# Graph attention and mixture layer: a third layer in split precision, node scores on GpSimd, and a reordered prologue

## The chip, the cores and the metric

One Trainium2 chip, all 8 of its cores, one launch. Every core has 128 rows of the 1024 nodes of each of 8 batches and writes their outputs. The metric is the device time of the slowest core in microseconds (us). TensorE is the matmul engine, VectorE, ScalarE and GpSimd compute elementwise, SyncE issues the transfers. Each engine takes its instructions in the order of its program and waits on semaphores.

## The reference, cut to what matters

```python
def _L0_gnn_ref(x, adj_matrix, W, a):            # x is the layer norm of the input, [8, 1024, 128]
    h = jnp.einsum('bnd,od->bno', x, W)
    a_left, a_right = (a[0, :D], a[0, D:])
    e = (h @ a_left)[:, :, None] + (h @ a_right)[:, None, :]
    e = jnp.where(e > 0, e, LEAKY_SLOPE * e)
    e = jnp.where(adj_matrix == 0, NEG_INF, e)
    alpha = jax.nn.softmax(e, axis=-1)
    return jnp.einsum('bij,bjd->bid', alpha, h)

def _L0_ffn_ref(x, ...):                         # 8 experts, 128 wide; x is again a layer norm
    feat = jnp.mean(x, axis=0)
    w = jax.nn.softmax(feat @ Wr + br, axis=-1)
    h = jnp.einsum('bfd,edh->bfeh', x, W1) + b1
    h = jax.nn.relu(_bn(h, g1, be1, m1, v1))
    h = jnp.einsum('bfeh,ehk->bfek', h, W2) + b2
    h = jax.nn.relu(_bn(h, g2, be2, m2, v2))
    y = jnp.einsum('bfeh,ehd->bfed', h, Wo) + bo
    return jnp.einsum('bfed,fe->bfd', y, w)
x = x + _L0_gnn_ref(_layernorm(x), adj, ...)
x = x + _L0_ffn_ref(_layernorm(x), ...)
```

(The program returns the result of the second part with the residual added.)

## The kernel before

Each core loads the whole of `x` (per batch 1024 nodes by 128, 512 KB, in pairs of node tiles), its own 128 nodes of all batches (`own`, 512 KB), and its 128 rows of the adjacency (512 KB per batch as int32). The names: `smalls` holds W, a and the parameters; `w_raw` the three weights of the eight experts.

**Queue of transfers.** SyncE issues everything: smalls, the two halves of x of batch 0, adjacency 0, x 1, adjacency 1, `own`, x 2, adjacency 2, x 3, the weights, and then adjacency and x of the later batches as buffers come free (`load_x`, L283; `load_adj`, L290).

**Prologue.** VectorE centres W (`W_stats`, `W_mean`, `Wc`, L730 to L734), TensorE makes from it the vector for the node scores (`wr_b`) and that for the own scores (`Wc_views`), with `keep_warm` matmuls between (L840), whose results nobody reads. GpSimd makes the scales and shifts of the batch norms (`bn_s`, `bn_t`). The own rows of batches 3 to 7 are transposed (L995) as soon as `own` is there.

**Attention, one batch per step.** For batch b: VectorE takes the statistics of all nodes (`batch_stats`, L573; `batch_variance`, L581) and the raw node scores (`node_sums`, L586, a product with a sum; half of the tiles come from GpSimd's product `xw`, L340, and a reduction, L601). GpSimd takes a power (`rstd`, L349) and scales the nodes (`xs`, L356). VectorE multiplies raw score and rstd into `r_kept` (`node_scores`, L626) and makes the own score (`l_col`, L618). TensorE writes r_kept to all rows by eight transposes and adds the mask by two matmuls with `neg_ident` (`row_scores`, L834 and L837; the mask is made by ScalarE, `non_edges`, L426). ScalarE makes the part above zero (`rising`, L435), VectorE the score and its minimum (`scores`, L634), ScalarE the exponentials (L444); TensorE transposes them (L851), ScalarE copies them to SBUF (L419), TensorE attends (`attend`, L862), ScalarE copies the result (`attT`), TensorE projects it (L872), and VectorE adds the residual (L646). In the loop over s on TensorE, rows(s+1) stands ahead of the transposes of step s, and attend(s) behind them:

```python
if s + 1 < B: row_scores(s + 1)
if s >= 1: project(s - 1)
transpose_probs(s)
if s == 0: second_scales()
attend(s)
```

`second_scales` (L962) broadcasts the layer-2 scales by eight transposes, ScalarE copies them (`copy_s2`), and VectorE scales W2 by them (`weights_scaled`, L678, in step 7). ScalarE rounds W1 to its high part in step 6 (`weights_hi`, L484), and GpSimd makes its low part by subtraction in two halves (`weights_lo`, L365).

**Expert layers.** A unit k is one expert and one half of the 1024 tokens (512 columns). Layer 1 is three single-pass matmuls of fp32r parts (high by high, low by high, high by low; L918 to L920). Layer 2 and layer 3 are one fp32 matmul each, which the profile shows as two passes (L934, L939). ScalarE does relu1 between, VectorE's `gate` (L696) the relu and the routing weight. The third layers of units 0 to 13 accumulate in banks 6 and 7; the order of a tick is layer 1 of unit t, layer 3 of the units that `third_layer_in` names, layer 2 of unit t-1. The last unit is cut in quarters. The router (mean of the tokens, softmax over eight) lies between units 3 and 5.

## Time and profile before

| what | value |
|---|---|
| median of 3 runs | 111.26 us (110.56 to 111.45) |
| the profiled execution | 111.66 us |
| its span (slowest core, core 7) | 109.9 us |
| spans of the cores 0 to 7 | 109.5, 106.4, 107.6, 108.9, 108.6, 109.1, 109.4, 109.9 us |
| mean granted TensorE clock, cores 0 to 7 | 0.969, 1.000, 0.999, 0.953, 0.984, 0.969, 1.000, 0.984 |
| TensorE busy | 93.0 us (85%) |
| VectorE, ScalarE, GpSimd busy | 69.7, 61.7, 50.2 us |

The span goes from the first to the last instruction of a core; the time of an execution has some 1.8 us around it. The profile shows one execution. "Busy" is the time in which an engine has an instruction under way. The granted clock is 1 at 2.4 GHz and 0.5 at 1.2 GHz. A matmul record of fp32 data is one of two passes, so a count of 10 keep-warm records is five matmuls.

### The profile page before, as it was taken

The page shows a single profiled execution, that of the slowest core. Times are in us where ns is not written, and L with a number is a line of the kernel's source. Part 1 is how long each engine was busy: PE and PEld are TensorE (multiplying, and loading weights), DVE is VectorE, ACT ScalarE, POOL GpSimd, SP SyncE. Part 2 cuts the span into 40 slices and gives each one's busy share as a digit, 9 for nine tenths or more (in the row PEclk, how much of TensorE's full clock was granted, in tenths as well). Part 3 has the DMA queues.
Part 4 walks back from the last instruction along what each step waited for, and adds up shares of the span by engine and source line. Part 5 has one row for each costly group of instructions (what it writes and reads, how often), then busy time and mean ns, then how long its engine had stood idle before and what let it go on. Part 6 is the DMA issues. An engine that isn't in the chain of part 4 may idle for free.

```text
span 109.9 us, 1696 instructions; the slowest of 8 cores (106.4 to 109.9 us)
## 1 busy us (share of the span) xinstructions
PE 93.0 (85%) x524; PEld 70.6 (64%) x524; DVE 69.7 (63%) x236; ACT 61.7 (56%) x102; POOL 50.2 (46%) x51
## 2 busy tenths in 40 slices
PE   4952279989787779898997999999999999999980
PEld 4842179879676669696866776767555544555460
DVE  0279989896999999999747752343635503163370
ACT  4114652898659498795999645889621032322200
POOL 3719859989459796895944970200000000000000
PEclk9999985999999999999999999999999999999999
DMA  2599999999881480000000000000000000010002
GB/s 76 169 268 353 304 334 365 307 291 343 312 328 37 149 239 3 0 3 3 0 6 0 0 0 0 0 0 0 6 0 0 0 0 0 0 69 27 0 0 95
DMA packets 3320, 11.23 MB, mean 102 GB/s; under 512 B 368, under 2 KB 752, under 8 KB 3184
## 3 DMA queue, kind: packets, MB, share of 16 engines
q1 hardware_dynamic: 3312, 11.13, 31.1%
q8 instruction: 4, 0.07, 0.3%
q14 instruction: 4, 0.03, 0.1%
HBM read 10.61 MB, written 0.52 MB: 101 GB/s over the span
## 4 chain that ended last, share of the span: by engine, by line
PE 63%; DMA 10%; DVE 10%; issue 7%; ACT 3%; POOL 3%; SPq 2%; ACTq 0%; DVEq 0%
PE bank L934 12%; PE bank L939 11%; DMA own<-x_own 10%; PE bank L862 9%; PE bank L834 6%; PE bank L918 3%; PE bank L920 3%; PE bank L919 3%; PE bank L837 2%; PE bank L842 2%; DVE y_out L586 2%; ACT probsT L419 2%; PE bank L851 2%; POOL x_rstd L363 1%; PE bank L978 1%
## 5 line engine op out<-in xcount | busy, mean ns | idle before, releaser
L475 ACT ACTIVATE a<-bank,bn_t,bn_s 128x512 f32<-128x512 f32 x16 | 12.5, 780 | 18.2 <-PE bank L920 18.1
L862 PE MATMUL bank<-probsT,xs 128*128 128x128 f32 x128 | 16.1, 279 | 2.9 <-ACT probsT L419 2.9
L862 PEld LDWEIGHTS bank<-probsT,xs 128*128 128x128 f32 x128 | 15.0, 192 | 4.3 <-issue 4.2
L349 POOL TENSOR_TENSOR n_rstd<-n_var,minus_half 128x8 f32<-128x8 f32 x8 | 13.2, 1644 | 7.5 <-DVE n_var L581 7.4
L696 DVE SCALAR_TENSOR_TENSOR a_g<-bank,neg_t,route_b 128x512 f32<-128x512 f32 x9 | 6.8, 751 | 13.7 <-PE bank L934 10.9
L934 PE MATMUL bank<-a,w_raw 128*128 128x512 f32 x30 | 15.4, 595 | 0.0
L356 POOL TENSOR_TENSOR xs<-x_t,n_rstd 128x1024 f32<-128x1024 f32 x8 | 15.4, 1925 | 0.0
L435 ACT ACTIVATE slope_part<-bank,l_col 128x1024 f32<-128x1024 f32 x8 | 8.9, 1117 | 9.9 <-PE bank L837 9.8
L834 PE MATMUL bank<-ident,r_kept 128*128 128x128 f32 x64 | 9.3, 292 | 5.5 <-DVE r_kept L626 5.1
L939 PE MATMUL bank<-a_g,w_raw 128*128 128x512 f32 x28 | 13.6, 592 | 0.0
L573 DVE BATCH_NORM_STATS2 n_stats<-x_t 128x6 f32<-128x256 f32 x32 | 11.8, 413 | 2.7 <-DMA x_t<-x_pairs 2.5
L834 PEld LDWEIGHTS bank<-ident,r_kept 128*128 128x128 f32 x64 | 7.6, 147 | 6.4 <-DVE r_kept L626 5.8
L586 DVE CUSTOM_DVE_ANT_0 y_out<-x_t,wr_b 128x128 f32<-128x128 f32 x40 | 11.7, 326 | 0.0
L918 PE MATMUL bank<-xT_hi,w_hi 128*128 128x512 f32 x16 | 10.5, 655 | 0.8 <-POOL w_lo L367 0.8
L426 ACT ACTIVATE mask<-adj_t,big 128x1024 bf16<-128x1024 int32 x8 | 9.3, 1160 | 3.0 <-DMA adj_t<-adj 3.0
L634 DVE CUSTOM_DVE_ANT_0 score<-bank,slope_part 128x1024 f32<-128x1024 f32 x8 | 9.7, 1213 | 0.3 <-ACT slope_part L435 0.3
L444 ACT ACTIVATE probs<-score,neg_max 128x1024 f32<-128x1024 f32 x8 | 9.3, 1158 | 1.1 <-DVE neg_max L634 1.1
L340 POOL TENSOR_TENSOR xw<-x_t,wr_b 128x512 f32<-128x512 f32 x6 | 7.8, 1298 | 2.9 <-DMA x_t<-x_pairs 2.9
L419 ACT ACTIVATE probsT<-bank 128x512 f32<-128x512 f32 x16 | 8.6, 596 | 0.0
L851 PE MATMUL bank<-ident,probs 128*128 128x128 f32 x64 | 8.3, 273 | 0.0
L934 PEld LDWEIGHTS bank<-a,w_raw 128*128 128x128 f32 x30 | 5.4, 190 | 4.5 <-issue 3.4
L842 PE MATMUL bank<-ident 128*128 128x128 f32 x36 | 6.8, 362 | 1.6 <-POOL ident L328 1.6
(122 smaller groups left out, 157.9 us busy)
## 6 DMA issues: line engine op xcount, KB each, us to landing
adj_t<-adj SPq DMA_DIRECT2D x8, 512.0 KB, 9.0
x_t<-x_pairs SPq DMA_DIRECT2D x7, 512.0 KB, 9.2
w_raw<-weights SPq DMA_DIRECT2D x1, 1536.0 KB, 16.7
x_t<-x_pairs SPq DMA_DIRECT2D x2, 256.0 KB, 5.1
own<-x_own SPq DMA_DIRECT2D x1, 512.0 KB, 10.8
out_T<-y_out SPq DMA_DIRECT2D x1, 256.0 KB, 2.1
out_T<-y_out SPq DMA_DIRECT2D x2, 128.0 KB, 2.3
small<-smalls SPq DMA_DIRECT2D x1, 117.0 KB, 2.5
```

Of the source, the lines that this page charges most:

```text
L349: tt(n_rstd[:, b % 3], n_var[:, b % 2], minus_half[:, 0:T], ALU.pow).then_inc(n_rstd_ready, 1)
L356: tt(xs[:, b % XS_SLOTS].rearrange("p (t e) d -> p t e d", e=2), pair_view(x_t[:, b % X_SLOTS]), n_rstd[:, b % 3].rearrange("p (t e) -> p ...
L419: return nc.scalar.activation(dst, src, ACT.Copy)
L475: nc.scalar.activation(a1[:, k % A1_SLOTS], bank[:, k % 2], ACT.Relu, bias=bn_t[:, e:e + 1], scale=bn_s[:, e:e + 1]).then_inc(a1_ready, 1)
L573: last = v.bn_stats(n_stats[:, b % 2, t], x_t[:, b % X_SLOTS, t * 2 * D:(t + 1) * 2 * D])
L586: return v.tensor_tensor_reduce(products, pair_view(x_t[:, b % X_SLOTS])[:, t // 2, t % 2], weights, 1.0, 0.0, ALU.mult, ALU.add, out)
L834: mm(rb[:, t * P:(t + 1) * P], r_kept[:, b % 2, t:t + 1].to_broadcast([P, P]), ident[:], start=(t % 4 == 0), stop=False, is_transpose=True)
L851: last = nc.tensor.transpose(bank[:, 2 + h, t * P:(t + 1) * P], probs[:, b % 2, q * P:(q + 1) * P], ident[:])
L862: last = mm(attT_ps, xs[:, b % XS_SLOTS, t], probsT[:, b % 2, t * P:(t + 1) * P], start=(t == 0), stop=(t == T - 1))
L918: mm(bank[:, k % 2], w1_hi[:, cols], xT_hi[:, half(h)], start=True, stop=False)
L934: mm(bank[:, 2 + k % 2], w_raw[:, 1, e * P:(e + 1) * P], a1[:, k % A1_SLOTS], start=True, stop=True).then_inc(z2_ready, 1)
L939: mm(bank[:, 6 + h], w_raw[:, 2, e * P:(e + 1) * P], a2_g[:, k % G_SLOTS], start=False, stop=(k in (E - 1, LAST - 2))).then_inc(y_psum, 1)
```

## The change

1. **Node scores.** For batches 2 to 7 the product of raw score and rstd is made by GpSimd, between its `rstd` and its `scaled`; the factor KEEP goes into `wr_b` once. Batches 0 and 1 stay on VectorE.
2. **Prologue.** x of batch 0's first half is loaded ahead of smalls, x 1 ahead of adjacency 0, x 2 ahead of `own`. VectorE takes two statistics of batch 0 ahead of W's. `second_scales` and four more keep-warms stand ahead of rows(0), the copies of the scales ahead of mask 0. rows(0) waits for the mask only behind its transposes. The scores of batch 0 stand behind the own and node scores of batch 1.
3. **W1's high part** is made in two halves, the first ahead of rising(7), and in step 7 `weights_scaled` stands behind the residual.
4. **Third layer.** Units 6 to 13 use fp32r parts as layer 1 does: VectorE splits the gated values (`split`), VectorE and GpSimd split Wo once.

```diff
+            load_x(1)
             load_adj(0)
-            load_x(1)
             load_adj(1)
+            load_x(2)
             sp.dma_start(own[:], x_own).then_inc(own_loaded, 16)
-            load_x(2)
...
+            def node_scores(b):
+                pool.wait_ge(n_rstd_ready, b + 1)
+                pool.wait_ge(r_raw_ready, b + 1)
+                pool.wait_ge(rb_psum, b - 1)
+                tt(r_kept[:, b % 2], r_raw[:, b % 2], n_rstd[:, b % 3], ALU.mult).then_inc(r_ready, 1)
...
                 if b < B:
                     rstd(b)
+                    node_scores(b)
                 scaled(b - 1)
...
             rstd2(3)
+            pool.wait_ge(wo_hi_ready, 1)
+            await_xn2(pool, B - 1)
+            tt(wo_lo[:], w_raw[:, 2], wo_hi[:].bitcast(F32), ALU.subtract).then_inc(wo_lo_ready, 1)
...
+            def last_weights_hi():
+                dve.wait_ge(w_loaded, 16)
+                v.tensor_copy(wo_hi[:], w_raw[:, 2]).then_inc(wo_hi_ready, 1)
+
+            def split(k):
+                dve.wait_ge(gate_ready, k + 1)
+                if k >= EARLY + 2:
+                    dve.wait_ge(y_psum, k - 1)
+                v.tensor_copy(a2_hi[:, k % 2], a2_g[:, k % G_SLOTS]).then_inc(g_hi_ready, 1)
+                dve.wait_ge(g_hi_ready, k - EARLY + 1)
+                v.tensor_tensor(a2_lo[:, k % 2], a2_g[:, k % G_SLOTS], a2_hi[:, k % 2].bitcast(F32), ALU.subtract).then_inc(g_lo_ready, 1)
...
                 if s == B - 1:
-                    weights_scaled()
                     normalise(2)
                 residual(s - 1)
+                if s == B - 1:
+                    weights_scaled()
...
             tokens_lo(2)
+            last_weights_hi()
             residual(B - 1)
...
             for k in range(LAST):
                 gate(k)
+                if k in SPLIT:
+                    split(k)
...
+                if k not in SPLIT:
+                    pe.wait_ge(gate_ready, k + 1)
+                    mm(bank[:, 6 + h], w_raw[:, 2, cols], a2_g[:, k % G_SLOTS], start=False, stop=False).then_inc(y_psum, 1)
+                    return
+                pe.wait_ge(wo_lo_ready, 1)
+                pe.wait_ge(g_hi_ready, k - EARLY + 1)
+                mm(bank[:, 6 + h], wo_hi[:, cols], a2_hi[:, k % 2], start=False, stop=False)
+                mm(bank[:, 6 + h], wo_lo[:, cols], a2_hi[:, k % 2], start=False, stop=False)
+                pe.wait_ge(g_lo_ready, k - EARLY + 1)
+                mm(bank[:, 6 + h], wo_hi[:, cols], a2_lo[:, k % 2], start=False, stop=(k in (E - 1, LAST - 2))).then_inc(y_psum, 1)
```

`SPLIT` is `range(EARLY, LAST - 1)`, units 6 to 13.

How this moves instructions is seen best in the order of three queues. First TensorE in the prologue of the kernel before, from the six keep-warms (each row is a line of the kernel, the operation, output and inputs, and the count; L834 is a row-score transpose, L837 a mask matmul, L995 the transposes of `own`):

```order
L842 MATMUL bank<-ident 128x128 x6
L834 MATMUL bank<-ident,r_kept 128x128 x8
L837 MATMUL bank<-mask,neg_ident 128x512 x2
L995 MATMUL bank<-ident,own 128x128 x5
L842 MATMUL bank<-ident 128x128 x7
```

The same place in the changed kernel, whose lines are numbered anew (L1009 are the scale transposes, L866 and L872 rows(0), L1040 those of `own`):

```order
L877 MATMUL bank<-ident 128x128 x6
L1009 MATMUL bank<-ident,bn_s 128x128 x8
L877 MATMUL bank<-ident 128x128 x4
L866 MATMUL bank<-ident,r_kept 128x128 x8
L872 MATMUL bank<-mask,neg_ident 128x512 x2
L1040 MATMUL bank<-ident,own 128x128 x5
L877 MATMUL bank<-ident 128x128 x7
```

The eight scale transposes, which stood behind the first transposed probabilities, and four keep-warms now stand ahead of rows(0).

Second, GpSimd in one attention step of the kernel before (`xw` is the product for the raw scores, `n_rstd` the power, `xs` the scaled nodes):

```order
L340 TENSOR_TENSOR xw<-x_t,wr_b 128x512
L349 TENSOR_TENSOR n_rstd<-n_var,minus_half 128x8
L356 TENSOR_TENSOR xs<-x_t,n_rstd 128x1024
L340 TENSOR_TENSOR xw<-x_t,wr_b 128x512
L363 TENSOR_TENSOR x_rstd<-x_var,minus_half 128x2
```

and in the changed kernel:

```order
L350 TENSOR_TENSOR xw<-x_t,wr_b 128x512
L359 TENSOR_TENSOR n_rstd<-n_var,minus_half 128x8
L366 TENSOR_TENSOR r_kept<-r_raw,n_rstd 128x8
L373 TENSOR_TENSOR xs<-x_t,n_rstd 128x1024
L350 TENSOR_TENSOR xw<-x_t,wr_b 128x512
L380 TENSOR_TENSOR x_rstd<-x_var,minus_half 128x2
```

`r_kept` now stands ahead of `xs` on GpSimd and no longer stands on VectorE behind `l_col`.

Third, ScalarE in step 6 of the kernel before, from the exponentials (`slope_part` is rising(7), `probsT` the copies ahead of attend(6)):

```order
L444 ACTIVATE probs,row_sum<-score,neg_max 128x1024
L419 ACTIVATE attT<-bank 128x128
L435 ACTIVATE slope_part<-bank,l_col 128x1024
L419 ACTIVATE probsT<-bank 128x512 x2
L419 ACTIVATE w_hi<-w_raw 128x1024
L419 ACTIVATE xT_hi<-bank 128x256
```

and in the changed kernel:

```order
L465 ACTIVATE probs,row_sum<-score,neg_max 128x1024
L440 ACTIVATE attT<-bank 128x128
L440 ACTIVATE w_hi<-w_raw 128x512
L456 ACTIVATE slope_part<-bank,l_col 128x1024
L440 ACTIVATE probsT<-bank 128x512 x2
L440 ACTIVATE w_hi<-w_raw 128x512
L440 ACTIVATE xT_hi<-bank 128x256
```

Half of the rounding of W1 moved ahead of rising(7) and of the copies.

## Rows read from the trace of the kernel before

**Rows 1.** The page, part 1: busy us of each engine, share of the span, instructions.

```profile
PE 93.0 (85%) x524; PEld 70.6 (64%) x524; DVE 69.7 (63%) x236; ACT 61.7 (56%) x102; POOL 50.2 (46%) x51
```

**Rows 2.** Core 7, timeline to 22 us (start, duration, engine, operation); last a window.

```profile
1.60 2.50 PE L842 MATMUL bank<-ident 128*128 128x128 f32 x10 [1.60 <-POOL ident L328]
...
5.44 1.58 PE L842 MATMUL bank<-ident 128*128 128x128 f32 x12
...
6.16 1.53 DVE L573 BATCH_NORM_STATS2 n_stats<-x_t 128x6 f32<-128x256 f32 x4 [2.09 <-DMA x_t<-x_pairs]
...
14.39 0.77 PE L995 MATMUL bank<-ident,own 128*128 128x128 f32 x5 [2.61 <-DMA own<-x_own]
...
15.00 2.75 PE L842 MATMUL bank<-ident 128*128 128x128 f32 x14
...
15.67 1.41 DVE L573 BATCH_NORM_STATS2 n_stats<-x_t 128x6 f32<-128x256 f32 x4 [0.45 <-DMA x_t<-x_pairs]
...
17.54 1.70 PE L834 MATMUL bank<-ident,r_kept 128*128 128x128 f32 x8
...
21.68 1.10 ACT L419 ACTIVATE s_b<-bank 128x512 f32<-128x512 f32 x2
...
17.00:22.00 5.00, 4.96 (x35) 0.81 1.03 336
```

**Rows 3.** Core 7, timeline of TensorE from rows(2), and of one VectorE product.

```profile
23.91 1.06 PE L834 MATMUL bank<-ident,r_kept 128*128 128x128 f32 x8 [0.43 <-issue]
...
27.40 2.03 PE L862 MATMUL bank<-probsT,xs 128*128 128x128 f32 x16
...
30.68 1.09 PE L834 MATMUL bank<-ident,r_kept 128*128 128x128 f32 x8 [1.14 <-DVE r_kept L626]
...
33.99 2.02 PE L862 MATMUL bank<-probsT,xs 128*128 128x128 f32 x16 [0.69 <-ACT probsT L419]
...
35.72 1.05 DVE L626 SCALAR_TENSOR_TENSOR r_kept<-r_raw,n_rstd 128x8 f32<-128x8 f32 x1
...
36.82 1.09 PE L834 MATMUL bank<-ident,r_kept 128*128 128x128 f32 x8 [0.69 <-DVE r_kept L626]
...
54.38 1.09 PE L834 MATMUL bank<-ident,r_kept 128*128 128x128 f32 x8
```

**Rows 4.** Core 7, timeline of GpSimd: a product of 8 columns, and an `xw`.

```profile
5.31 0.20 POOL L379 TENSOR_TENSOR bn_s<-bn_s,small 128x8 f32<-128x8 f32 x1
...
35.45 1.29 POOL L340 TENSOR_TENSOR xw<-x_t,wr_b 128x512 f32<-128x512 f32 x1
```

**Rows 5.** Core 7: a window of TensorE, the chain of waits, and VectorE's scaling of W2.

```profile
57.83:64.78 6.95, 5.92 (x37) 1.00 0.00 0
...
58.17 0.95 ACT w_hi L419
...
59.20 1.27 POOL w_lo L367
60.47 1.65 POOL x_rstd L363
...
62.14 1.32 DVE xn L670
...
59.77 1.78 DVE L682 TENSOR_TENSOR w_raw<-w_raw,s_b 128x1024 f32<-128x1024 f32 x1
```

**Rows 6.** Core 7, chain of waits in a late tick: layer 1, layer 3, layer 2.

```profile
101.12 0.23 PE bank L919
...
101.58 0.86 PE bank L939 x2
102.44 0.86 PE bank L934 x2
```

**Rows 7.** Core 7, groups by form on VectorE (count, then busy us, mean ns).

```profile
L696 DVE SCALAR_TENSOR_TENSOR a_g<-bank,neg_t,route_b 128x512 f32<-128x512 f32 x9 | 6.8, 751 | 13.7 <-PE bank L934 10.9 <-PE bank L939 1.7 <-issue 1.1
...
L725 DVE TENSOR_TENSOR y_out<-bank,yc_T 128x512 f32<-128x512 f32 x2 | 1.4, 686 | 0.1
```

More of the change, by code:

```diff
@@ L136, in gat_moe @@
         a2_g = sb("a2_g", [P, G_SLOTS, HALF])
+        a2_hi = sb("a2_hi", [P, 2, HALF], F32R)
+        a2_lo = sb("a2_lo", [P, 2, HALF], F32R)
         y_out = sb("y_out", [P, TOK])
@@ L230, in gat_moe @@
         gate_ready = sem("gate_ready")
+        g_hi_ready = sem("g_hi_ready")
+        g_lo_ready = sem("g_lo_ready")
+        wo_hi_ready = sem("wo_hi_ready")
+        wo_lo_ready = sem("wo_lo_ready")
         y_psum = sem("y_psum")
@@ L274, in gat_moe @@
         last_y_ps = [bank[:, 4, 0:QUARTER], bank[:, 5, 0:QUARTER]]
+        SPLIT = range(EARLY, LAST - 1)
         def quarter(i):
@@ L365, in weights_lo @@
             def weights_lo(part):
-                pool.wait_ge(w_hi_ready, 1)
+                pool.wait_ge(w_hi_ready, part + 1)
                 tt(w1_lo[:, half(part)], w_raw[:, 0, half(part)], w1_hi[:, half(part)].bitcast(F32), ALU.subtract).then_inc(w_lo_ready, 1)
@@ L482, in relu2, with weights_hi @@
                 nc.scalar.activation(a2[:, k], bank[:, 2 + k % 2], ACT.Relu, bias=bn_t[:, E + e:E + e + 1]).then_inc(a2_ready, 1)
-            def weights_hi():
+            def weights_hi(part):
                 act.wait_ge(w_loaded, 16)
-                copy(w1_hi[:], w_raw[:, 0]).then_inc(w_hi_ready, 1)
+                copy(w1_hi[:, half(part)], w_raw[:, 0, half(part)]).then_inc(w_hi_ready, 1)
             def copy_s2(h):
@@ L492, in _ @@
             act.wait_ge(wr_psum, 1)
-            copy(wr_b[:], bank[:, 6, 0:D]).then_inc(wr_ready, 1)
+            nc.scalar.activation(wr_b[:], bank[:, 6, 0:D], ACT.Copy, scale=KEEP).then_inc(wr_ready, 1)
             act.wait_ge(Wc_psum, 1)
             copy(Wc_views[:], bank[:, 4, 0:2 * D + 1]).then_inc(Wc_ready, 1)
+            copy_s2(0)
+            copy_s2(1)
             act.wait_ge(consts, 3)
@@ L623, in node_scores @@
                 dve.wait_ge(r_raw_ready, b + 1)
-                if b >= 2:
-                    dve.wait_ge(rb_psum, b - 1)
-                v.scalar_tensor_tensor(r_kept[:, b % 2], r_raw[:, b % 2], KEEP, n_rstd[:, b % 3], ALU.mult,
-                                       ALU.mult).then_inc(r_ready, 1)
+                v.tensor_tensor(r_kept[:, b % 2], r_raw[:, b % 2], n_rstd[:, b % 3], ALU.mult).then_inc(r_ready, 1)
             def scores(b):
@@ L726, in output @@
                                 yc_T[:].unsqueeze(1).to_broadcast([P, HALF // P, P]), ALU.add).then_inc(done, 1)
+            batch_stats(0, range(TP // 2))
             dve.wait_ge(small_loaded, 16)
@@ L734, in _ @@
             v.tensor_scalar(Wc[:], W_sb, W_mean[:, 0:1], None, ALU.subtract).then_inc(W_step, 1)
-            batch_stats(0)
+            batch_stats(0, range(TP // 2, TP))
             batch_variance(0)
@@ L748, in _ @@
             node_sums(1, range(1, DVE_TILES[1]))
-            scores(0)
             own_sum(1)
-            node_sums_rest(1)
             own_score(1)
             node_scores(1)
+            scores(0)
             batch_stats(2)
```

33 lines of the change are left out of this document (16 added, 17 removed).

## The prediction, made before the changed kernel was run

> **What bounds the kernel now.** I read the page first, then the chain of waits, then the timeline of core 7 (the slowest) stage by stage, then the groups by form. The span is 109.9 us and TensorE is busy for 93.0 of them [rows 1]; no other engine that computes is over 63%. So the question in each stage is what TensorE waits for, and what of its own work can shrink. "Step s" below is one pass of the attention loop, and rows(b) is the group of eight row-score transposes and two mask matmuls of batch b.
>
> There are four stages. (1) To rows(1) at 17.54: TensorE waits for DMA. The transposes of `own` start at 14.39, when `own` has landed; then come the seven keep-warm matmuls (with one more in the records, 14 passes in 2.75) and rows(1) at 17.54 [rows 2]. (2) Steps 1 to 6: the starts of rows(2), (3) and (4) are 23.91, 30.68 and 36.82, and rows(3) and rows(4) wait 1.14 and 0.69 us for `r_kept` of VectorE [rows 3]. That is an 8-element multiply that takes 1.05 us at 35.72, because GpSimd's `xw` product runs from 35.45 to 36.74 beside it; the same product of 8 columns takes 0.20 alone [rows 3, 4]. Later steps have the same period (rows(7) starts at 54.38). (3) From attend(6) at 57.83 to attend(7) at 64.78 TensorE is busy for 5.92 of 6.95; the chain of waits runs through the high part of W1 on ScalarE, its low part and a power on GpSimd, and `xn` on VectorE [rows 5]. (4) From there to the end TensorE never stops: units of layer 1 (0.70), layer 3 (0.86), layer 2 (0.86) [rows 6].
>
> **Prologue.** Batch 1 moves ahead of adjacency 0, and `own` moves behind batch 2. Batch 2 landed at 15.67, 1.28 us after `own` at 14.39, and both are 512 KB; so I take 15.67 as the new landing of `own` and some 14.4 for batch 2 [rows 2]. TensorE's own transposes stand in its queue ahead of keep-warm and rows(1), so: 15.67 + 0.62 (transposes) + 14 passes. At full speed 12 passes took 1.58, at the start 10 passes took 2.50 [rows 2]; the first pace gives 1.7, the second 3.1. I take 2.0: rows(1) at 18.3, which is **+0.8**. Bounds: -0.9 if `own` lands as early as before, +1.8 if all passes are slow.
>
> The other arrivals must lie in front of that. Two bn_stats of batch 0 now precede W's statistics, and x's first half was waited for until 6.16 [rows 2]. It is now first in the queue, I take 5.5 to 6.2; W's centring is then ready at some 6.9 to 7.5 instead of 4.1. Behind it come four Wc matmuls, six keep-warms, eight scale transposes (moved here from step 0) and four more keep-warms, all of them ahead of rows(0): some 48 passes, 5 us at full and 10 at half speed. On ScalarE the two s2 copies (1.10 together [rows 2]) now wait for them ahead of mask 0. I get: scales done near 11.8, copies to 12.6, mask 0 to 13.8, rows(0) to 14.3, rising to 15.4, mask 1 to 16.6, `own` copy to 17.2, exponentials to 18.4. Rows(1) needs mask 1 and the scores of batch 0 (VectorE, some 16.9), so all fit under 18.3 by about 1 us. On VectorE scores(0) now also stands behind r_kept(1), which may meet GpSimd's `xw` and take over 1 us as at 35.72; that is in the 16.9.
>
> The Trainium skill, page "TensorE: Matmul & The Clock Gate" (part 1), says that an idle array falls back from 2.4 to 1.2 GHz. The trace agrees in kind: the granted clock of 17 to 22 us was 0.81 after the wait for `own` [rows 2]. By that page the longer gap ahead of Wc would make this work slow; what this does to the time is the first rival, from rows.
>
> **Steps 1 to 6.** r_kept of batches 2 to 7 leaves VectorE and goes to GpSimd between the power and the `xs` product, at 0.20 us [rows 4]. It needs r_raw of its batch, which VectorE finishes before the scores of the step before, so r_kept is ready before `score_ready` and rows(b) no longer waits behind an occupied port. GpSimd waits there for r_raw instead, and `xs` of the batch before is queued behind it: at most 1.5 us later, while its reader attends some 3 us later. What is late next is the loop TensorE-ScalarE-TensorE: rows(b+1), rising, copy of the transposed probabilities, attend(b), rows(b+2). The trace shows its length: from rows(3) at 30.68 to attend(2) at 33.99 is 3.31, and attend takes 2.02, plus 0.11 for x1's transpose: 5.44. With `own_rows` (rows(2) to attend(1), 23.91 to 27.40) it is 3.49 + 2.02 + 0.11 = 5.62 [rows 3]. In the steps with the shift matmuls it is 0.8 longer, which is the old period of 6.14.
> - rows(1) to rows(2): 6.37 before, 5.4 now (the second scales leave TensorE and 1.10 leaves ScalarE ahead of mask 2): **-1.0**.
> - rows(2) to rows(3): 6.77 before, 5.62 now: **-1.15**.
> - rows(3) to rows(4): 6.14 before, 5.44 now: **-0.7**.
> - rows(4) to rows(7): no change, those loops already have the length of the TensorE-ScalarE work.
> All three together lie between 0 (VectorE stays the bound) and -2.85. I take the whole.
>
> **Step 6 and 7.** The first half of w1_hi (some 0.5, half of the 0.95 of the whole [rows 5]) now stands on ScalarE between attT and rising(7), and ScalarE has no gap there: **+0.5** for attend(6). In return w1_lo's first half is made 2 to 3 us earlier, layer1(0) starts right behind attend(6), and rstd2 and `normalise(2)` no longer wait behind w_lo and the 1.78 us scaling of W2 (now behind residual). From attend(6) to attend(7) it was 6.95 with 5.92 busy, so at least 1.0 is waiting; the last matmul of each run of work counts some 0.16 longer as busy than the next one waits for it (that is how the end of a matmul is modelled), three times, so 1.5 is the most. I take **-1.25** (bounds 0 and -1.5) [rows 5].
>
> **Third layer.** Units 6 to 13, eight of them, take three single-pass matmuls of 0.23 instead of one of two passes of 0.43: 0.70 for 0.86 each [rows 6], 8 x 0.16 = **-1.3**. VectorE adds a copy and a subtraction per unit, 128x512 from SBUF. Nearest rows: the output addition of that shape 0.69, half of the W2 scaling 0.89 (under a busy GpSimd) [rows 5, 7]; the copy, with one input, lies between half of the first and the second. I take 0.6 and 0.69. With the gate's 0.75 [rows 7] that is 2.04 per unit, and TensorE's unit is now 0.70 + 0.70 + 0.86 = 2.26, so VectorE follows; layer3(k) stands 2.9 us behind layer2(k) in TensorE's queue. Unit 11 also carries the first output addition (0.69) and runs 0.5 late, within that slack. The copy of Wo (1024 columns, 0.6 to 1.8) lies in VectorE's 2.8 us wait ahead of residual(7); w_lo of Wo lies on GpSimd, which has nothing more to do.
>
> The Trainium skill, "GPSIMD Engine Reference" (8, key points), says that GpSimd shares its SBUF interfaces with VectorE, with contention for instructions in a two-port mode or with two SBUF inputs. The r_kept row agrees (1.05 for a product that takes 0.20 on GpSimd [rows 3, 4]). It speaks against the new w_lo of Wo, about 2.5 us on GpSimd beside the router's little VectorE operations; by it some of those would end up to 2 us late, and the sum would be 1 us higher.
>
> **Sum.** +0.8 - 1.0 - 1.15 - 0.7 + 0.5 - 1.25 - 1.3 = -4.1 on core 7. Another core may now be the slowest, and some waits that I don't see will stay: I take 0.5 off the gain, -3.6. The profiled execution took 111.66 (its span and 1.8 around it): 111.66 - 3.6 = 108.1. The median of the runs shown is 111.26, 0.4 lower.
>
> **Rivals.**
> - *The prologue runs at half speed.* For: 48 passes now stand behind a TensorE gap of some 3 us, and ScalarE's masks behind them. Against: keep-warms are there, and `own` gives 1 us of cover. At the slow pace the chain from Wc at 6.9 takes 10 us, then `own` transposes and keep-warm 4: rows(1) at 21.5 instead of 18.3, 108.1 + 3.2 = 111.3. Chance 0.09.
> - *VectorE stays the bound of the steps*, or GpSimd's new wait hands its delay on through `xs` and the next power. For: VectorE has 5 us of work in a step of 5.4. Then the 2.85 shrink to about 0.5: 108.1 + 2.3 = 110.4. Chance 0.12.
> - *Slower: the split starves TensorE.* If the copy and the subtraction take what GpSimd needs for that shape, 1.27 each [rows 5], a unit on VectorE is 3.3 instead of 2.41 on TensorE before; six units in a row lose 0.9 each and the 1.3 are gone: 108.1 + 1.3 + 5.3 = 114.7. It decides from a pair of 1.66 (tail no faster), and the whole kernel is slower from a pair of some 2.1. Against: VectorE's rows of such shapes are 0.69 to 0.89. Chance 0.05.
> - *The w_lo of Wo delays the router* by more than the 1.05 us that the route has in hand: 109. Chance 0.04.
>
> **Numbers.** Forecast 0.70: 108.1, its own range 106.7 to 109.4. From no change a measurement tells about 1%. Faster by over 1%: the forecast, the router case and two thirds of the second rival, 0.82. Within 1%: the first rival and the rest of the second, 0.12. Slower: 0.06. The range that leaves out no more than 2 in 10 is 106.4 to 110.2.
>
> **What would show it.** In the new timeline: `own` transposes near 15.7 and rows(1) near 18.3; rows(3) and rows(4) with no wait for r_kept, 5.4 apart; attend(6) to attend(7) in 5.7; three matmuls of 0.23 in the third layer without idle TensorE between 66 and 103; copy plus subtraction under 1.66. It is wrong if rows(1) starts past 20, if rows of step 2 to 4 stay 6.1 apart, or if TensorE waits for `a2_lo`.

## The result and the profile after

| | before | changed |
|---|---|---|
| median of 4 runs each | 111.36 us (110.56 to 112.85) | 108.24 us (107.3 to 110.2) |
| ratio | | 0.966, 95% interval 0.957 to 0.976 |
| the profiled execution | 111.66 us | 107.38 us |
| its slowest core | core 7, 109.9 us | core 3, 105.2 us |

The change is faster by 3.4%; 108.1 was forecast. The profiled execution, on which the forecast was built, went from 111.66 to 107.38, -4.3 for the -3.6 forecast. (Executions that were disturbed on one die are left out of the ratios, so a ratio can differ a little from that of the medians.) TensorE is busy for 1.5 us less than in [rows 1] in a span that is 4.7 us shorter, so most of the gain is waiting that went, not work. The page, part 1, and the granted clock of part 2:

```profile
PE 91.5 (87%) x540; PEld 73.2 (70%) x540; DVE 72.9 (69%) x247; ACT 61.5 (58%) x103; POOL 54.1 (51%) x58
...
PEclk9999999999999999999999999999999999999999
```

The cores differ by 2.7 us. Their spans and mean granted clocks, the quickest, the slowest and the one with the lowest clock:

```profile
core 2: 102.5 us, clock 1.000
core 3: 105.2 us, clock 0.998
...
core 6: 104.9 us, clock 0.984
```

**The prologue** of core 3, its timeline (start, duration, engine, operation, and in brackets the idle time ahead and what ended it), answers to [rows 2]:

```profile
7.00 0.80 PE L1027 MATMUL bank<-Wc,small 128*128 128x128 f32 x2 [2.90 <-DVE Wc L767]
...
11.21 1.74 PE L1009 MATMUL bank<-ident,bn_s 128*128 128x128 f32 x8
...
12.31 1.27 ACT L440 ACTIVATE s_b<-bank 128x512 f32<-128x512 f32 x2 [3.23 <-PE bank L1009]
...
16.54 1.23 DVE L653 CUSTOM_DVE_ANT_0 score<-bank,slope_part 128x1024 f32<-128x1024 f32 x1 [1.51 <-ACT slope_part L456]
...
17.40 0.77 PE L1040 MATMUL bank<-ident,own 128*128 128x128 f32 x5 [2.04 <-DMA own<-x_own]
...
18.00 1.73 PE L877 MATMUL bank<-ident 128*128 128x128 f32 x14
...
19.56 1.04 PE L866 MATMUL bank<-ident,r_kept 128*128 128x128 f32 x8
```

TensorE still waits for `own` (L1040), now 2.04 us, and it lands at 17.40 on this core. What is new lies behind the wait: the 14 keep-warm passes take 1.73, where they took 2.75 on core 7 before, and rows(1) follows without a wait.

**The steps** on core 7, timeline of TensorE, answer to [rows 3]. Before, rows(2), (3), (4) and (7) started at 23.91, 30.68, 36.82 and 54.38:

```profile
18.26 1.06 PE L866 MATMUL bank<-ident,r_kept 128*128 128x128 f32 x8
...
23.39 1.04 PE L866 MATMUL bank<-ident,r_kept 128*128 128x128 f32 x8
...
28.81 1.04 PE L866 MATMUL bank<-ident,r_kept 128*128 128x128 f32 x8
...
32.06 2.02 PE L897 MATMUL bank<-probsT,xs 128*128 128x128 f32 x16 [0.69 <-ACT probsT L440]
...
34.04 1.04 PE L866 MATMUL bank<-ident,r_kept 128*128 128x128 f32 x8
...
51.28 1.04 PE L866 MATMUL bank<-ident,r_kept 128*128 128x128 f32 x8
...
55.03 2.02 PE L897 MATMUL bank<-probsT,xs 128*128 128x128 f32 x16 [0.52 <-ACT probsT L440]
...
60.33 1.95 PE L897 MATMUL bank<-probsT,xs 128*128 128x128 f32 x16
```

rows(3), which waited 1.14 us for `r_kept`, and rows(4), which waited 0.69, have no wait any more, nor has any other rows(b). The wait that is left in a step is 0.69 for ScalarE's copy of the transposed probabilities, the loop that the prediction named as next. GpSimd's product, on core 3, and ahead of it VectorE's reduction that completes the raw scores:

```profile
26.94 0.68 DVE L623 TENSOR_REDUCE r_raw<-xw 128x4 f32<-128x512 f32 x1
...
27.75 0.20 POOL L366 TENSOR_TENSOR r_kept<-r_raw,n_rstd 128x8 f32<-128x8 f32 x1 [0.81 <-POOL n_rstd L359]
```

It takes 0.20 us, and rows(3) needs it only at 30.09. The bracket names `n_rstd`, GpSimd's own power, but that had ended at 26.95; the reduction ends at 26.94 + 0.68 = 27.62, so what GpSimd waits 0.81 us for is the raw scores.

**Step 6 to 7**, the window of TensorE from attend(6) to attend(7) on core 7, answers to [rows 5] (length, TensorE busy and instructions, then the other engines):

```profile
55.03:60.33 5.30, 5.30 (x38) 4.75 (x39) 3.96 (x10) 4.69 (x11) 4.30 (x6) 1.00 0.01 3
```

Before it was 5.92 busy in 6.95; now there is no idle time at all.

**The third layer**, the chain of waits on core 3 in a late tick, and VectorE's groups by form from 70 us on, answer to [rows 6, 7]:

```profile
97.44 0.23 PE bank L979
97.67 0.23 PE bank L980
97.90 0.23 PE bank L982
98.14 0.86 PE bank L968 x2
```

```profile
L715 DVE SCALAR_TENSOR_TENSOR a_g<-bank,neg_t,route_b 128x512 f32<-128x512 f32 x9 | 6.7, 749 | 2.6 <-PE bank L968 1.9 <-PE bank L975 0.5
L730 DVE TENSOR_TENSOR a_lo<-a_g,a_hi 128x512 fp32r<-128x512 f32 x8 | 5.5, 692 | 0.3
...
L728 DVE CAST a_hi<-a_g 128x512 fp32r<-128x512 f32 x8 | 3.4, 427 | 0.9 <-PE bank L982 0.7
```

Three passes of 0.23 make 0.70 for the 0.86 before, and VectorE pays 0.427 + 0.692 = 1.12 us for a split.

**Where the time went, term by term.** On core 7, which the prediction used, and on all eight cores of the two profiled executions (rows(b) and attend(b) are starts):

| stretch | core 7 before, after | change | forecast | all cores before | all cores after |
|---|---|---|---|---|---|
| landing of `own` | 14.39, 15.97 | +1.58 | +1.28 | 13.4 to 14.4, mean 13.81 | 14.7 to 17.4, mean 15.84 |
| `own` to rows(1) | 3.15, 2.29 | -0.86 | -0.5 | 2.2 to 5.2, mean 3.97 | 2.2 to 2.3, core 6 3.55; mean 2.37 |
| rows(1) | 17.54, 18.26 | +0.72 | +0.8 | mean 17.78 | mean 18.21 |
| rows(1) to (2) | 6.37, 5.13 | -1.24 | -1.0 | 5.75 to 6.43 | 5.11 to 5.36 |
| rows(2) to (3) | 6.77, 5.42 | -1.35 | -1.15 | 5.47 to 6.77 | 5.42 |
| rows(3) to (4) | 6.14, 5.23 | -0.91 | -0.7 | 5.90 to 6.14 | 5.23 |
| rows(4) to (7) | 17.56, 17.24 | -0.32 | 0 | 17.56 | 17.25 |
| rows(7) to attend(6) | 3.45, 3.75 | +0.30 | +0.5 | 3.44 | 3.75 |
| attend(6) to (7) | 6.95, 5.30 | -1.65 | -1.25 | 6.95 | 5.29 |
| attend(7) to the end | 45.12, 43.57 | -1.55 | -1.3 | 44.8 to 45.3 | 43.5 to 43.7 |

Core 7 gained 6.0 us where 4.1 were forecast, but it is no longer the slowest. Core 3 is, because `own` landed there 1.43 later than on core 7. From rows(2) on all cores run alike after the change, so what decides the slowest core is the landing of `own` and how fast TensorE gets from there through rows(1). That the same makes the spread from one execution to the next is likely, but only one execution of each series has a trace.

### The profile page after: what moved, and what is told of

Same layout as the page of the kernel before. It is cut to its first block, busy times and chain, and to the rows that moved or that the text cites. A ratio compares the mean times of both kernels' runs of the same rounds, so it can differ in the third digit from the quotient of the medians.

```text
span 105.2 us, 1763 instructions; the slowest of 8 cores (102.5 to 105.2 us)
## 1 busy us (share of the span) xinstructions
PE 91.5 (87%) x540; PEld 73.2 (70%) x540; DVE 72.9 (69%) x247; ACT 61.5 (58%) x103; POOL 54.1 (51%) x58
## 4 chain that ended last, share of the span: by engine, by line
PE 67%; DMA 12%; ACT 7%; issue 7%; SPq 3%; DVE 1%; ACTq 0%; DVEq 0%
PE bank L897 13%; DMA own<-x_own 12%; PE bank L968 12%; PE bank L866 5%; PE bank L975 5%; PE bank L952 4%; PE bank L954 4%; PE bank L953 4%; ACT probsT L440 3%; PE bank L872 3%; PE bank L982 2%; PE bank L979 2%; PE bank L980 2%; ACT slope_part L456 2%; PE bank L886 2%
## 5 line engine op out<-in xcount | busy, mean ns | idle before, releaser
L608 DVE CUSTOM_DVE_ANT_0 y_out<-x_t,wr_b 128x128 f32<-128x128 f32 x40 | 12.4, 345 | 0.3 <-ACT wr_b L514 0.3
L877 PE MATMUL bank<-ident 128*128 128x128 f32 x44 | 8.2, 355 | 1.6 <-POOL ident L338 1.6
L877 PEld LDWEIGHTS bank<-ident 128*128 128x128 f32 x44 | 7.5, 262 | 1.6 <-POOL ident L338 1.6
L866 PE MATMUL bank<-ident,r_kept 128*128 128x128 f32 x64 | 8.4, 274 | 0.0
L715 DVE SCALAR_TENSOR_TENSOR a_g<-a,neg_t,route_b 128x512 f32<-128x512 f32 x6 | 4.3, 749 | 5.0 <-PE bank L975 2.6
L886 PEld LDWEIGHTS bank<-ident,probs 128*128 128x128 f32 x64 | 7.3, 141 | 0.2
```

What stands on the lines that cost most here:

```text
L608: return v.tensor_tensor_reduce(products, pair_view(x_t[:, b % X_SLOTS])[:, t // 2, t % 2], weights, 1.0, 0.0, ALU.mult, ALU.add, out)
L866: mm(rb[:, t * P:(t + 1) * P], r_kept[:, b % 2, t:t + 1].to_broadcast([P, P]), ident[:], start=(t % 4 == 0), stop=False, is_transpose=True)
L877: mm(bank[:, 5, 0:P], ident[:], ident[:], start=True, stop=True)
L886: last = nc.tensor.transpose(bank[:, 2 + h, t * P:(t + 1) * P], probs[:, b % 2, q * P:(q + 1) * P], ident[:])
```

## The experiments

Each is the changed kernel with one edit. The ratios are to the kernel before, on the same chip. The intervals between rows and attends of the profiled execution hardly vary from core to core (0.02 us where nothing is said), so they tell parts of 0.3 us that the total can't. The changed kernel itself came out at 0.966 of the kernel before in the table above and, run again, at 0.955 (the mean of 106.08 and 106.82, the two executions that count, beside 111.45). So a ratio tells parts of the change down to about 1% only.

### The changed kernel again

> The changed kernel unaltered, as the yardstick of this series. Both theories: ratio to the kernel before 0.96 to 0.97, attend(6) to attend(7) in 5.3 us, a late tick of TensorE in 2.25 us.

Median 107.56 us (106.08 to 110.06), beside 111.48 of the kernel before. In the profiled execution the slowest core spans 104.7 us; `own` lands between 14.9 and 16.2 and rows(1) starts between 17.05 and 18.35. From rows(2) to attend(7), every interval is that of the table to 0.03. One core has slow keep-warms (2.54 for 1.73). So the intervals repeat, and the difference between the cores lies ahead of them.

### The split undone

```diff
-        SPLIT = range(EARLY, LAST - 1)
+        SPLIT = range(0)
...
-            last_weights_hi()
```

(and `wo_lo` on GpSimd is left out with it)

> The changed kernel with the third layer whole again for all units. Theory (TensorE's own work is the term): a late tick goes from 2.25 back to 2.41 us, the stretch from attend(7) to the end is 1.3 us longer, everything ahead of attend(7) stays, ratio to before 0.975 to 0.985. Rival (the split only trades TensorE's time for the wait on VectorE): the tail is less than 0.5 us longer, ratio unchanged.

From attend(7) to the end it is 44.75 to 45.3 us (median of the cores 44.8), where the changed kernel has 43.5, and everything ahead is unchanged: the split is worth 1.3 us, as forecast. The median is 108.78, 1.2 above the changed kernel of the same comparison; ratio 0.967 (0.961 to 0.972), where the changed kernel has 0.955 beside it. The ratio is below the 0.975 to 0.985 expected, because the changed kernel itself was quicker in this comparison; the difference between the two is as expected.

### A split that costs more

```diff
                 v.tensor_tensor(a2_lo[:, k % 2], ...)
+                for i in range(2):
+                    if k > EARLY: dve.wait_ge(extra, 2 * (k - EARLY) - 1 + i)
+                    v.tensor_tensor(probs[:, i, 0:HALF], a2_g[:, k % G_SLOTS], a2_hi[:, k % 2].bitcast(F32), ALU.subtract).then_inc(extra, 1)
```

> The changed kernel with two more subtractions of 128x512 per unit on VectorE, whose results nobody reads. A unit on VectorE is then 1.85 + 2 x 0.63 = 3.1 us against 2.25 of TensorE. Theory of the slower rival: the tail is paced by VectorE, TensorE waits for the parts, 4 to 6 us longer, ratio 1.00 to 1.02. Against it (VectorE's slack is larger than the queue order suggests): under 2 us longer.

The two subtractions (their results aren't read) bring the pair of 1.12 to 2.41 us. The end takes 49.1 us instead of 43.5, 5.6 more; the ratio is 1.011 (1.002 to 1.021), slower than before the change by about 1%. Timeline of VectorE and TensorE on core 3:

```profile
91.06 0.43 DVE L729 CAST a_hi<-a_g 128x512 fp32r<-128x512 f32 x1
...
91.64 0.47 PE L984 MATMUL bank<-a_hi,wo_hi 128*128 128x512 f32 x1 [0.37 <-DVE a_hi L729]
...
92.13 1.29 DVE L735 TENSOR_TENSOR probs<-a_g,a_hi 128x512 f32<-128x512 f32 x2
...
94.12 0.43 DVE L729 CAST a_hi<-a_g 128x512 fp32r<-128x512 f32 x1
```

A unit now takes 94.12 - 91.06 = 3.06 us, which is VectorE's gate, copy and three subtractions (0.75 + 0.43 + 0.69 + 1.29 = 3.16, less what overlaps), and TensorE waits for `a_hi`. So the rival "the split starves TensorE" is a real mechanism, and it names the right place. It didn't come because the pair costs 1.12, where the rival needed 1.66. No run has a pair near 1.66, but the rival's own sum can be held against this one: six units that each lose 3.16 - 2.41 = 0.75 make 4.5 us over the third layer left whole, and measured are 49.1 - 44.8 = 4.3.

### The node scores back on VectorE

```diff
                     rstd(b)
-                    node_scores(b)
...
+                if b >= 2:
+                    dve.wait_ge(rb_psum, b - 1)
...
+                    node_scores(s + 1)
```

> The changed kernel with r_kept of batches 2 to 7 back on VectorE. Theory (r_kept behind the occupied port was the bound of steps 2 to 4): rows(2) to rows(3) and rows(3) to rows(4) go from 5.4 and 5.2 back to 5.6 to 6.1 us, TensorE waits for r_kept again, rows(1) to rows(7) 1.5 to 2.5 us longer, ratio 0.98 to 0.99. Rival (the gain of the steps is that of the scales and the new loads): the rows stay 5.2 to 5.4 apart, ratio unchanged.

Median 108.75; ratio 0.975 (0.970 to 0.979). rows(2) to (3) is 5.5 to 6.3 (for 5.42), rows(3) to (4) 5.8 to 6.14 (for 5.23), rows(4) to (7) 17.55 (for 17.25), rows(7) to attend(6) 3.62 (for 3.75). On core 0 rows(1) to attend(7) is 61.37 - 17.39 = 43.98, where the changed kernel has 42.04 (59.08 - 17.04), 1.9 us more; over the eight cores it is 1.0 to 2.35 more, and the median is 1.6. That is what the scores on GpSimd are worth. The old wait is back on core 0:

```profile
33.52 1.30 POOL L350 TENSOR_TENSOR xw<-x_t,wr_b 128x512 f32<-128x512 f32 x1
...
33.78 1.06 DVE L647 TENSOR_TENSOR r_kept<-r_raw,n_rstd 128x8 f32<-128x8 f32 x1
...
34.90 1.09 PE L868 MATMUL bank<-ident,r_kept 128*128 128x128 f32 x8 [0.70 <-DVE r_kept L647]
```

VectorE's product of 8 columns ends when GpSimd's `xw` ends (33.78 + 1.06 = 34.84, 33.52 + 1.30 = 34.82), and rows(4) waits for it. The ratio of 0.975 is below the 0.98 to 0.99 expected; beside the 0.955 of the changed kernel in this comparison it is 2% more.

### W1's high part and the scaling of W2 put back

```diff
-                if s == B - 2:
-                    weights_hi(0)
...
+                    weights_hi(0)
...
+                    weights_scaled()
                     normalise(2)
```

> The changed kernel with the high part of W1 made in one stretch behind mask work of step 6 and the scaling of W2 ahead of the normalisation again. Theory: attend(6) starts 0.3 to 0.5 us earlier after rows(7), attend(6) to attend(7) goes from 5.3 to about 6.9 us, net 1.2 us later, ratio 0.975 to 0.985. Rival (the gap there was a consequence of VectorE's delays in the steps and is gone anyway): attend(6) to attend(7) stays under 5.8 us.

Median 109.0; ratio 0.976 (0.970 to 0.982). attend(6) to (7) is 6.54 for 5.29, rows(7) to attend(6) 3.57 for 3.75: 1.07 us net on every core. The total says more (ratio 0.976 for 0.955), but three of the eight cores also have slow keep-warms here. Core 7, timeline:

```profile
54.56 1.15 ACT L440 ACTIVATE w_hi<-w_raw 128x512 fp32r<-128x512 f32 x2
...
55.27 1.28 POOL L384 TENSOR_TENSOR w_lo<-w_raw,w_hi 128x512 fp32r<-128x512 f32 x1 [2.12 <-ACT w_hi L440]
...
56.36 1.27 DVE L700 TENSOR_TENSOR w_raw<-w_raw,s_b 128x1024 f32<-128x1024 f32 x1
56.50 1.68 POOL L380 TENSOR_TENSOR x_rstd<-x_var,minus_half 128x2 f32<-128x2 f32 x1
...
58.21 1.73 DVE L688 TENSOR_SCALAR xn<-x,x_stats,x_rstd 128x128 f32<-128x128 f32 x2 [0.59 <-POOL x_rstd L380]
```

Both parts of the old chain are there. GpSimd waits 2.12 us for `w_hi` ahead of `w_lo`, and its power on two columns takes 1.68 beside VectorE's scaling; VectorE's `xn` waits 0.59 for that power. In the changed kernel, where the scaling comes later, the same power took 0.70:

```profile
54.70 0.70 POOL L380 TENSOR_TENSOR x_rstd<-x_var,minus_half 128x2 f32<-128x2 f32 x1
```

### The whole prologue put back

```diff
-            load_x(1)
             load_adj(0)
+            load_x(1)
             load_adj(1)
-            load_x(2)
             sp.dma_start(own[:], x_own).then_inc(own_loaded, 16)
+            load_x(2)
...
-            second_scales()
-            keep_warm(4)
```

(and VectorE's order, smalls first, and the scales and their copies in step 0, as before the change)

> The changed kernel with the old order of the loads, of VectorE's first work and of the scale transposes and their copies. Theory (own is what the start of rows(1) hangs on, and it was moved back by one batch): own lands 1.0 to 1.6 us earlier, rows(1) starts 0 to 1 us earlier where TensorE is at its upper clock and up to 1 later where it is not, rows(1) to rows(2) 0.5 to 1 us longer (scales back), ratio 0.965 to 0.975, so the prologue is worth about nothing. Rival (the prologue is a gain of its own): rows(2) starts over 1 us later than in the changed kernel on most cores, ratio above 0.975.

Median 107.65; ratio 0.965 (0.959 to 0.971), which isn't told from the changed kernel (0.966 and 0.955). `own` lands 2.0 us earlier than after the change (mean 13.82, for 15.84) and rows(1) starts only 0.5 earlier (mean 17.73, for 18.21). The rest is given back in two ways: the keep-warms are slow on six of eight cores, and rows(1) waits for `r_kept` of batch 1 on three. rows(2) to (3) is 6.06 for 5.42. The prologue of the change, the largest piece of its diff, is worth nothing that the total can tell, which is about 1 us.

The second way is seen in the kernel before as well, on core 4, a row that the prediction hadn't used (TensorE, and last the product on VectorE that it waits for):

```profile
13.38 0.82 PE L995 MATMUL bank<-ident,own 128*128 128x128 f32 x5 [0.45 <-DMA own<-x_own]
14.04 1.73 PE L842 MATMUL bank<-ident 128*128 128x128 f32 x14
17.97 1.09 PE L834 MATMUL bank<-ident,r_kept 128*128 128x128 f32 x8 [2.20 <-DVE r_kept L626]
...
16.31 1.60 DVE L626 SCALAR_TENSOR_TENSOR r_kept<-r_raw,n_rstd 128x8 f32<-128x8 f32 x1
```

Here the clock was full and `own` early, and TensorE waited 2.20 us for the scores of batch 1. It wasn't x 1 that was late: VectorE had its share of the raw scores by 13.4. But in this order `r_kept` of batch 1 stands behind the scores of batch 0 (14.12 to 15.35), and then takes 1.60 us beside GpSimd's `xs` (15.95 to 17.89). In the changed kernel it stands ahead of the scores of batch 0 and takes 0.17. Five of the eight cores of before show such a wait (0.27 to 2.37 us); none does after the change.

### The scales alone put back

```diff
-            copy_s2(0)
-            copy_s2(1)
...
-            second_scales()
-            keep_warm(4)
...
+                if s == 0:
+                    second_scales()
```

> The changed kernel with the scale transposes, their copies and the four keep-warms back out of the prologue, the new loads kept. Theory: rows(0) starts 1 to 3 us earlier but rows(1) does not, since own lands at 15 to 17 us; rows(1) to rows(2) goes from 5.1 back to 5.5 to 6 us; total 0.3 to 0.8 us slower than the changed kernel. Rival (the added matmuls keep TensorE's clock up, and that is their worth): the keep-warms and rows(1) run at the lower clock on several cores, and rows(1) starts over 1 us later there.

Median 110.17; ratio 0.988 (0.981 to 0.995): at least 2 us worse than the changed kernel, where 0.3 to 0.8 were expected, and worse than with the whole prologue put back. The rival that stood beside the expectation came true. On seven of eight cores the keep-warms are slow, and `own` to rows(1) takes 3.7 to 4.1 us for 2.2. The granted clock is 0.50 on core 4 from 17.34 to 21.40 us, and 1.00 on core 3 from 14.37 to 16.50. TensorE on core 4, then on core 3, the one core that kept its clock:

```profile
17.34 1.33 PE L1038 MATMUL bank<-ident,own 128*128 128x128 f32 x5 [4.85 <-DMA own<-x_own]
18.46 3.19 PE L878 MATMUL bank<-ident 128*128 128x128 f32 x14
```

```profile
14.37 0.77 PE L1038 MATMUL bank<-ident,own 128*128 128x128 f32 x5 [2.95 <-DMA own<-x_own]
14.97 1.73 PE L878 MATMUL bank<-ident 128*128 128x128 f32 x14
```

The copies themselves cost where they stand now: rows(2) to (3) is 6.06 for 5.42 on every core, and rows(1) to (2) is unchanged, 5.11 to 5.14, on five of them.

### Keep-warms alone in place of the scales

```diff
-            second_scales()
-            keep_warm(4)
+            keep_warm(8)
```

(the scales and copies in step 0, as in the last)

> The changed kernel with the scale transposes and their copies back in step 0, but eight keep-warms where they and the four keep-warms stood, so TensorE does as much in the prologue as in the changed kernel. Theory (the added work of TensorE keeps the upper clock for own and rows(1)): from the transposes of own to rows(1) 2.2 us on most cores as in the changed kernel, not 3.6 to 4.1 as without it; rows(2) to rows(3) 6.05 us instead of 5.42 because of the copies; 0.6 us slower than the changed kernel, ratio 0.965 to 0.975. Rival (the place of the scale transposes itself matters, or the clock follows something else): own to rows(1) is above 3 us on half of the cores or more, ratio above 0.98.

Median 108.05 (106.3 to 108.25). In the profiled execution seven of eight cores keep the full clock: the keep-warms take 1.73 and `own` to rows(1) 2.2 to 2.7 us. So it isn't the scales that keep the clock but that TensorE has as much work there, whatever the work is. rows(2) to (3) stays at 6.06. In the profiled executions the mean span of the cores is 105.7 in the last experiment and 103.9 in the changed kernel. Of these 1.9 us some 1.4 are the clock (mean of `own` to rows(1): 3.76 there, 2.37 after the change; 0.2 of it was given back by an earlier landing) and 0.64 the copies.

### Without the four keep-warms

```diff
             second_scales()
-            keep_warm(4)
```

> The changed kernel without the four keep-warms ahead of rows(0). Theory (work of TensorE right ahead of rows(0) is what carries the clock over the wait for own): more cores at the lower clock, own to rows(1) above 3 us on three or more cores, ratio 0.97 to 0.985. Rival (the scale transposes are enough): own to rows(1) 2.2 us on most cores, ratio unchanged at 0.96 to 0.97, since own covers the 0.9 us that the four take.

Median 107.71; ratio 0.971 (0.965 to 0.977). In the profiled execution four of eight cores have slow keep-warms (2.85 to 3.19), against one of eight in each profiled execution of the changed kernel; the slowest of them, core 7, spans 106.6. The median doesn't tell it from the changed kernel. The mean of `own` to rows(1) is 2.96, between 2.37 and 3.76. But four other experiments leave this prologue as it is (the split undone, the costlier split, the node scores, W1), and their profiled executions have 3, 3, 1 and 3 slow cores and means of 2.34 to 2.59; over all six executions it is 12 of 48 cores. Four of eight is little more than that, so that the four keep-warms do part of the work is likely and not shown. The scales out of the prologue, with 7 of 8, or the whole of it put back, with 6 of 8, do stand apart.

### `own` ahead of batch 2

```diff
             load_adj(1)
-            load_x(2)
             sp.dma_start(own[:], x_own).then_inc(own_loaded, 16)
+            load_x(2)
```

> The changed kernel with own loaded ahead of batch 2 instead of behind it. Theory (own ends the wait ahead of rows(1)): own lands 1.0 to 1.5 us earlier, rows(1) 0.5 to 1.5 us earlier, the kernel 0.5 to 1 us faster than the changed one, ratio 0.955 to 0.963. Rival (batch 2, or scores(0) behind r_kept(1), is next in line right away): rows(1) moves by less than 0.4 us and the ratio stays.

Median 105.72 (105.68 to 107.02); ratio 0.954 (0.946 to 0.961), the best of the study together with the next one. In the medians it is 2 us better than the changed kernel; in the executions that the ratios use it is 0.9 (mean 106.0 for 106.9), and the intervals of the ratios overlap. The traces are clearer: the latest rows(1) starts at 18.02, where the changed kernel has 19.56 and 18.35, and the slowest core spans 103.6 for 105.2 and 104.7. `own` lands at 13.0 to 14.4 (mean 13.6 for 15.8), and all cores keep the full clock. Core 3:

```profile
15.13 0.71 PE L1040 MATMUL bank<-ident,own 128*128 128x128 f32 x5
...
15.68 1.73 PE L877 MATMUL bank<-ident 128*128 128x128 f32 x14
...
17.86 1.06 PE L866 MATMUL bank<-ident,r_kept 128*128 128x128 f32 x8 [0.46 <-DVE neg_max L653]
```

TensorE no longer waits for `own` on seven cores (their transposes start at 13.5 to 15.3, behind rows(0)); it waits there 0.45 or 0.46 us (on core 2 1.58) for the scores of batch 0, the end of the chain scales, copies, mask 0, rising that the prediction had worked out. rows(1) starts at 17.04 in the mean for 18.21, and the cores now span 102.4 to 103.6.

### Then mask 0 ahead of the copies

```diff
-            copy_s2(0)
-            copy_s2(1)
             non_edges(0)
+            copy_s2(0)
+            copy_s2(1)
```

(with `own` ahead of batch 2, as above)

> own ahead of batch 2 as in own_early, and on ScalarE mask 0 ahead of the two scale copies. Theory (with own early, rows(1) waits for scores(0), and that for mask 0 behind the copies): rows(0)'s mask matmuls and rising(0) 0.5 to 1 us earlier, rows(1) 0.3 to 0.8 us earlier than in own_early, 0.2 to 0.5 us faster, ratio 0.948 to 0.953. Rival (r_kept(1) and l_col(1), behind GpSimd's power, hold scores(0) anyway): rows(1) moves by less than 0.2 us.

Median 105.85 (105.68 to 106.46); ratio 0.954 (0.949 to 0.958). rows(1) starts 0.3 earlier again (mean 16.70), and the total doesn't move. Core 0 shows why, in step 2:

```profile
26.55 1.15 ACT L447 ACTIVATE mask<-adj_t,big 128x1024 bf16<-128x1024 int32 x1 [1.58 <-DMA adj_t<-adj]
...
27.76 0.43 DVE L595 BATCH_NORM_STATS2 n_stats<-x_t 128x6 f32<-128x256 f32 x1 [1.15 <-DMA x_t<-x_pairs]
```

ScalarE waits for an adjacency and VectorE for an x. rows(3) to (4) is 5.2 to 6.15 for 5.23. On cores 0 and 1, whose rows(1) starts at 16.08 and 16.26, rows(1) to (4) is 17.0 for 15.8, so waits for the transfers of the next batches take that gain back, and they span 103.4. Cores 4 and 5 span 103.5 for another reason: their rows(1) starts only at 17.49 and 17.34.

### With three keep-warms instead of seven behind `own`

```diff
-            keep_warm(7)
+            keep_warm(3)
```

(with both edits above)

> own_mask with three keep-warms behind the transposes of own instead of seven. Theory: where own is the last to come, rows(1) starts 0.9 us earlier (8 passes less), elsewhere nothing changes; 0 to 0.5 us faster than own_mask. Rival (the clock): TensorE waits longer for scores(0) with nothing to do and falls to its lower clock in rows(1) on some cores, which costs 0.5 to 1 us there.

Median 106.62 (105.58 to 107.05); ratio 0.958 (0.951 to 0.965), no gain. The keep-warms take 0.83, and rows(1) then waits 0.54 to 1.35 for the scores of batch 0; it starts at 16.63 in the mean for 16.70. The mean clock of every core stays at 0.996 or more. The seven keep-warms cost nothing any more.

## Why the prediction was right, and where it wasn't

**The total** (108.1 for 108.24 measured) is closer than its parts are. The sum for core 7 was -4.1, core 7 measured -6.0, and the slowest core, now core 3, gives -4.7 in span. The 0.5 that was taken off because "Another core may now be the slowest" stood for 1.3. So parts that came out larger than forecast were paid back by a core that was later than forecast. That the median of 108.24 meets 108.1 to 0.1 us is luck; the profiled execution, from which the sum starts, took 107.38.

**Prologue, +0.8.** Measured +0.72 on core 7, by the mechanism forecast: `own` landed where batch 2 had (15.97, forecast 15.67), and the passes behind it took 1.73, forecast 2.0. Two things were missed. The spread of the landing, 14.7 to 17.4, is what makes the slowest core: one landing, read on one core, was taken for all. And the chain ahead of it came about 1 us later than forecast (scales done at 12.95 on core 3, forecast 11.8; scores of batch 0 at 17.8, forecast 16.9). It was covered, as said, but by the late `own`, and it is what shows when `own` comes earlier. Of the 48 passes that the prediction counted ahead of rows(0), the trace has 35 (7.00 to 13.68 on core 3).

**First rival, the prologue at half speed.** It came in part, and the added work had an effect of the other sign that the prediction did not see. Part of the new work did run slowly (12 passes of keep-warm on core 3 in 2.91, 0.24 each, although the granted clock shown for 8 to 10 us is 1.00). But behind the wait for `own` the work ran at full speed on 7 of 8 cores, where with the scales and keep-warms taken out 7 of 8 were slow. (The rival's sum has a slip too: 6.9 + 10 + 4 is 20.9, not 21.5.) The Trainium skill, "TensorE: Matmul & The Clock Gate" (part 1), says that an idle array falls back from 2.4 to 1.2 GHz, and this case agrees in kind: with the scales put back, fourteen passes in 3.19 us, at a granted clock of 0.50, came behind an idle stretch of 4.85. But the length of that one stretch doesn't sort the cores: after the change core 4 idled 2.67 us and kept the full clock, core 6 idled 2.49 and lost it. What decides between them stays open.

**rows(1) to (2), -1.0.** Size right for core 7 (-1.24), reason wrong. The term rested on "the second scales leave TensorE and 1.10 leaves ScalarE". With them put back, the interval stays at 5.11 to 5.14 on five of eight cores, and rows(2) to (3) grows by 0.64 instead. On the typical core of before the interval was 5.76, not 6.37; core 7's rows(1) itself ran slowly (1.70 for 1.04). With the prologue alone undone it is 5.11 to 5.7, with the scores alone undone 5.11 to 5.56. Each of the two new parts nearly suffices without the other, so this term can't be given to one of them.

**rows(2) to (4), -1.15 and -0.7.** Right in place, mechanism and about in size (-1.35, -0.91). The second rival (VectorE stays the bound) is refuted by the missing wait and by the experiment with the scores put back. The loop TensorE, ScalarE, TensorE was worked out 0.2 too long: 5.62 and 5.44, measured 5.42 and 5.23. So was the step with the shift matmuls: 5.44 + 0.8 is 6.24 and not the 6.14 named, and rows(4) to (5) measured 6.04. And the 0.20 that was called "the same product" alone is a row of GpSimd; on VectorE it takes 0.17. rows(4) to (7), forecast unchanged, gained 0.31 for the same reason, since putting the scores back gives 17.55 again.

**Step 6 and 7, +0.5 and -1.25.** Measured +0.30 and -1.65, net -1.35 for -0.75. The half of w_hi costs 0.18 at attend(6) by its own experiment (3.75 for 3.57), not 0.5. The bound of 1.5 on the second was wrong: it subtracted three modelled ends from 5.92, and TensorE's work in that stretch is 5.30 when nothing interrupts it, so 1.65 could go, and all of it went. Undoing this part gives 1.07 back and not the whole 1.35; which other part the rest of some 0.3 hangs on isn't shown.

**Third layer, -1.3.** Measured 1.3 with the split undone (core 7 against before gives 1.55), by the mechanism forecast. The copy took 0.43 (0.6 assumed), the subtraction 0.69 as assumed. The rival had the kernel slower than before from a pair of some 2.1; with a pair of 2.41 it was, by 1.1% (0.2% to 2.1%).

**The router** wasn't delayed. GpSimd's `wo_lo` runs from 67.39 to 69.76, beside the router on VectorE (core 3):

```profile
67.39 2.37 POOL L435 TENSOR_TENSOR wo_lo<-w_raw,wo_hi 128x1024 fp32r<-128x1024 f32 x1 [0.78 <-DVE xn L689]
...
69.54 0.24 DVE L840 TENSOR_SCALAR logit_off<-logits,logit_max 128x8 f32<-128x8 f32 x1
```

The Trainium skill, "GPSIMD Engine Reference" (8, key points), names VectorE instructions with two inputs in SBUF, or in a two-port mode, for the contention. The trace agrees on two inputs: `r_kept`, two SBUF inputs, was held to 1.06 us beside `xw`, and the router's operations beside `wo_lo`, with one tensor in SBUF each, took 0.16 to 0.24. The prediction had set it against every small operation.

**The parts together.** From rows(1) to attend(7) the typical core took 45.7 us before (cores 0 and 3 to 6: 45.6 to 45.8) and 42.05 after, -3.65. Alone, the parts are worth 1.6 (scores, the median of the cores), 0.64 (copies) and 1.07 (W1 and W2), 3.3 together; the rest of 0.3 is shared between them, as in rows(1) to (2), where either of two suffices. With 1.3 from the third layer and rows(1) later by 0.4 in the mean, the typical core gains some 4.5.

## What to carry to other kernels

Read the landing of a transfer on all cores before a sum is built on one: the slowest core is the one where it lands last, and moving one 512 KB transfer behind another put it 2.2 us later here and cost about 1 us of the total, 2 in the medians, as much as the largest real gains brought. Undo the parts of a change one by one even when the total came out as forecast; here the largest edit was worth nothing that the total could tell, since it held a gain (`r_kept` of batch 1 ahead of the scores of batch 0, and the clock kept up) and a loss (`own` late), and taking the loss out made the best kernel of the study, 105.7 us. Count slow cores over all executions that share a stage before a difference of a few cores is read as an effect. When a wait is removed, ask which of the next two waits is already just behind it: `own`, then the scores of batch 0 (0.45 us), then the transfers.
